# The first of four rows through all eight experts densely, with its convolution ahead of the dispatched experts

## The chip, the cores and the metric

The kernel runs on one core of a Trainium2 chip. The metric is the time of one execution in microseconds (us) on the device, the median of three runs. Engines: PE (TensorE, matrix products), DVE (VectorE), ACT (ScalarE), POOL (GpSimd, which also issues the indirect DMAs) and SP (SyncE, which issues the plain DMAs). Each runs its own instructions in the order in which they are written and waits on semaphores.

## The reference

The input x is 4 rows of 1024 tokens of 128 features, float32. Four blocks are added to x one after the other, each on a layer-normalised x: a selective scan over each row, a mixture of experts, a gated convolution along each row, and the same mixture again.

The mixture flattens the tokens to 4096 and sends each to one of 8 experts:

```python
logits = x @ Wr + br;  probs = softmax(logits);  gate = max(probs);  idx = argmax(probs)
mask = one_hot(idx, 8);  pos = cumsum(mask, axis=0) * mask
mask = mask * (pos < 512)                       # capacity 4096 / 8
combine = gate * mask * one_hot(pos, 512)       # also the dispatch: inputs are scaled by the gate
h = relu(einsum(dispatched x, W1) + b1);  eo = einsum(h, W2) + b2
out = sum over expert and slot of eo * combine
```

A token whose place is beyond its expert's capacity gets nothing. The convolution block multiplies two short-filtered streams of the normalised row, convolves the product along the row with a filter made by a small network, gates it and projects it with w_out.

## The kernel before

Tokens lie on partitions, 8 tiles of 128 to a row. The scan comes first (to about 218 us); its last row's sums are turned back to tokens by a "tail" that PE and ACT run among the first routing steps.

**Routing** (class Router) goes row by row. DVE takes statistics (L882), ACT the inverse deviations (L893, L895), DVE the choice (L959 to L985), ACT the probabilities (L990), PE counts places with triangular products (`count`, L998 to L1002), and DVE `place` (L1012 to L1030) writes for each token the slot to which it goes. The running count is carried from row to row, so rows are placed in order.

**Dispatch and experts.** `Router.scatter` (L1036) lets POOL issue one indirect DMA for each tile of 128 tokens, from x to slots in DRAM: 32 for four rows. SP waits for all of them (`Experts.sync`) and loads each expert's 512 slots. Scaling is by DVE for experts 0 to 2 (L1301), by ACT from 3 on (L1257); PE transposes (L1170, L1195), multiplies by w1 (L1176, L1202), ACT rectifies (L1249, L1271), PE multiplies by w2 (L1183, L1211), DVE adds (L1313, L1327), SP stores the replies. Then POOL gathers every token's row back with one indirect DMA for each tile (L1157), again 32.

**Convolution** (class Conv). For each row: DVE statistics, ACT deviations, normalisation (row one by DVE, L1490, in two halves; the others by ACT, L1504), PE transposes (L1062), ACT copies them (L1070), PE makes two streams (L1521), ACT takes them (L1529) and applies the first tap (L1538), DVE the other two (L1548), POOL multiplies the streams (L1561) and adds a bias to x (L1571), PE transposes and convolves (L1592), DVE gates (L1603, L1606), PE projects (L1611), DVE adds to x (L1619). Behind it follow the second routing's statistics, logits (L945), choice and place of that row. The filter's small network and its Toeplitz table (L1429 to L1469, L1416, L1437, L1452) are made once, between the routing and the experts.

**The order** of all this is written out by hand for each engine in `mixtures_and_conv`; every call below is one such step. On POOL the end is: bias of the fourth row, scatter of the first row (second layer), product of the fourth row, the other three rows' scatters, then the 32 indirect sends of the replies (L1348).

## Time and profile before

| | |
|---|---|
| median of three runs | 484.39 us (484.35 to 487.34) |
| profiled execution | 484.63 us, span 482.8 us |
| busy in the span | DVE 345.8 us (72%), POOL 309.3 (64%), PE 294.4 (61%), ACT 211.8 (44%) |
| first layer's scatters on POOL | 228.8 to 269.1 us |
| experts of the first layer on DVE | 273.6 to 303.2 us |
| gathers on POOL | 306.1 to 353.0 us |
| second layer's last scatter begins | 429.0 us |

The trace was taken on one execution of the program. Times in rows are microseconds from the start of the span. A row names the engine, the line of the kernel, the operation, what it writes and reads, and in brackets how long the engine had been idle and what ended that. A clock of 1.00 is TensorE at 2.4 GHz, 0.50 at 1.2 GHz. Matrix products of float32 appear as two passes each.

### The profile page before, as it was taken

The numbers are of one execution on the slowest core, as the hardware profiler recorded it, in microseconds if no ns is written. First come the engines' busy times: TensorE is split into PE (matmuls) and PEld (weight loads), VectorE is DVE, ScalarE is ACT, GpSimd is POOL, SyncE is SP. The second block draws the span as 40 slices with busy tenths as digits, with TensorE's granted clock in tenths as the row PEclk, the third lists the DMA queues.
The fourth block names the chain that finished last, engine by engine and source line by source line (L and its number), as shares of the span: only waits on it lengthen the run. The fifth ranks groups of instructions, "written<-read, shape, count | busy, mean of one in ns | idle before, by whom it ended". The sixth has DMA issues, their size and how long they took to land.

```text
span 482.8 us, 4946 instructions
## 1 busy us (share of the span) xinstructions
PE 294.4 (61%) x1327; PEld 153.9 (32%) x1327; DVE 345.8 (72%) x794; ACT 211.8 (44%) x346; POOL 309.3 (64%) x218
## 2 busy tenths in 40 slices
PE   3978755297895896896011278065887867207920
PEld 2333311040340340353010255023536756205510
DVE  4798679999999999997770267154598878407730
ACT  2787466245655555641110167043776411004910
POOL 2141139789999999993777200477874626744776
PEclk9988887577788687678555599566879979557975
DMA  7114212290010010010721334111120213123300
GB/s 198 38 66 132 66 65 65 76 376 39 0 45 0 0 45 1 0 45 1 228 80 61 113 89 148 56 50 38 40 64 0 79 44 95 58 88 88 109 29 13
DMA packets 29160, 34.12 MB, mean 71 GB/s; under 512 B 5489, under 2 KB 20863, under 8 KB 29133
## 3 DMA queue, kind: packets, MB, share of 16 engines
q1 hardware_dynamic: 24236, 25.39, 17.2%
q0 software_dynamic: 4096, 7.71, 5.2%
q10 hardware_dynamic: 800, 0.71, 0.5%
q8 instruction: 11, 0.18, 0.2%
q14 instruction: 17, 0.13, 0.1%
HBM read 14.43 MB, written 20.19 MB: 72 GB/s over the span
## 4 chain that ended last, share of the span: by engine, by line
DVE 25%; issue 24%; PE 21%; POOL 15%; ACT 7%; DMA 4%; DVEq 3%; ACTq 1%; POOLq 0%; SPq 0%
DVE states L825 13%; POOL x L1157 5%; ACT scaled L1257 3%; POOL slots L1036 3%; POOL out L1348 3%; POOL states L810 2%; PE ps L1195 2%; DVE stats L882 2%; PE ps L1611 2%; PE ps L548 1%; PE ps L575 1%; PE ps L1211 1%; PE ps L1592 1%; PE ps L691 1%; DMA x<-answers,put 1%
## 5 line engine op out<-in xcount | busy, mean ns | idle before, releaser
L810 POOL TENSOR_TENSOR states<-states,c_rows 128x1024 f32<-128x1024 f32 x60 | 144.4, 2446 | 22.9 <-DVE states L825 22.6
L825 DVE TENSOR_TENSOR_SCAN states<-ps,inp 128x1024 f32<-128x1024 f32 x64 | 140.5, 2261 | 0.4 <-ACT ps L786 0.4
L786 ACT ACTIVATE ps<-ps,bias_p,scale_p 128x1024 f32<-128x1024 f32 x64 | 74.9, 1177 | 64.5 <-PE ps L676 64.2
L1036 POOL DMA_INDIRECT slots<-x,put x64 | 62.7, 979 | 40.6 <-DVE put L1030 22.4
L676 PE MATMUL ps<-stack,sel 96*128 96x512 bf16 x128 | 49.7, 483 | 35.2 <-DVE states L825 35.0
L1157 POOL DMA_INDIRECT x<-answers,put x32 | 32.2, 1006 | 46.0 <-DMA answers<-reply 37.0
L1348 POOL DMA_INDIRECT out<-reply,home x32 | 32.0, 999 | 19.2 <-DVE reply L1327 11.6
L691 PE MATMUL ps<-states,red 128*32 128x512 f32 x256 | 41.6, 764 | 2.5 <-POOL states L810 2.5
L676 PEld LDWEIGHTS ps<-stack,sel 96*128 96x128 bf16 x128 | 8.8, 104 | 75.7 <-DVE states L825 64.7
L1301 DVE TENSOR_SCALAR scaled<-rows 128x128 f32<-128x128 f32 x24 | 6.5, 344 | 35.4 <-DMA rows<-slots 35.3
L882 DVE BATCH_NORM_STATS2 stats<-x 128x6 f32<-128x128 f32 x96 | 19.7, 276 | 14.1 <-DMA x<-answers,put 14.0
L1327 DVE SCALAR_TENSOR_TENSOR reply<-ps,rows,kept 128x128 f32<-128x128 f32 x64 | 18.6, 345 | 12.1 <-PE ps L1211 8.2
L1170 PE MATMUL ps<-const,scaled 128*128 128x128 f32 x8 | 3.1, 439 | 32.5 <-DVE scaled L1301 18.6
L1521 PE MATMUL ps<-c_xt,c_w_in 128*128 128x512 f32 x32 | 21.0, 799 | 3.2 <-ACT c_xt L1070 3.2
L1548 DVE SCALAR_TENSOR_TENSOR c_s<-c_u,c_w_tap,c_s 128x1024 f32<-128x1024 f32 (+1 forms) x20 | 20.6, 1071 | 2.8 <-ACT c_s L1538 2.5
L893 ACT ACTIVATE rstd<-spread 128x8 f32<-128x8 f32 (+1 forms) x13 | 2.7, 208 | 45.4 <-DVE neg_mean L888 45.4
L1592 PE MATMUL ps<-toep,c_vt 128*128 128x256 f32 (+1 forms) x72 | 17.5, 404 | 7.9 <-ACT c_vt L1070 7.9
L283 POOL TENSOR_TENSOR in_rstd<-in_spread,neg_half 128x4 f32<-128x4 f32 x8 | 8.2, 1029 | 18.0 <-DVE in_spread L428 18.0
L279 POOL TENSOR_TENSOR rest<-states,part 128x1024 f32<-128x1024 f32 x4 | 8.5, 2132 | 17.0 <-ACT part L351 17.0
L1313 DVE SCALAR_TENSOR_TENSOR kept<-b,rows 128x128 f32<-128x128 f32 x64 | 18.1, 344 | 0.6
L1211 PE MATMUL ps<-w,hidden 128*128 128x128 f32 x112 | 16.2, 288 | 3.1 <-ACT hidden L1271 3.1
L1592 PEld LDWEIGHTS ps<-toep,c_vt 128*128 128x128 f32 x72 | 14.5, 225 | 11.0 <-issue 8.9
(174 smaller groups left out, 606.3 us busy)
## 6 DMA issues: line engine op xcount, KB each, us to landing
slots<-zero SPq DMA_DIRECT2D x8, 528.0 KB
rows<-slots SPq DMA_DIRECT2D x16, 264.0 KB, 3.1
steps<-part SPq DMA_DIRECT2D x4, 768.0 KB, 3.3
stack<-steps SPq DMA_DIRECT2D x12, 256.0 KB, 4.0
answers<-x SPq DMA_DIRECT2D x4, 512.0 KB, 3.6
answers<-reply SPq DMA_DIRECT2D x8, 256.0 KB, 3.2
out<-x SPq DMA_DIRECT2D x4, 512.0 KB, 3.5
x<-in_x SPq DMA_DIRECT2D x3, 512.0 KB, 5.1
```

What stands on the lines that cost most here:

```text
L676: last = pe.matmul(bank(ps, slot(b, u) + q), sel[0:PARTS * QUARTER, (g % QG) * P:(g % QG + 1) * P], stack[:, g // QG, bass.ds(b * SEQ + q ...
L691: last = pe.matmul(ps[c * QUARTER:(c + 1) * QUARTER, (6 + q) * HALF:(7 + q) * HALF], red[:, r * QUARTER:(r + 1) * QUARTER], h[:, (QUARTERS ...
L786: act.activation(bank(ps, slot(b, u), 2), bank(ps, slot(b, u), 2), ACT.Exp, scale=m["scale_p"][:, group(u):group(u) + 1], bias=m["bias_p"] ...
L810: eng.tensor_tensor(h[:, u * SEQ:(u + 1) * SEQ], h[:, u * SEQ:(u + 1) * SEQ], c_rows[:, b * SEQ:(b + 1) * SEQ], ALU.mult).then_inc(done, 1)
L825: dve.tensor_tensor_scan(h[:, u * SEQ:(u + 1) * SEQ], bank(ps, slot(b, u), 2), inp[:, b * SEQ:(b + 1) * SEQ], 0.0, ALU.mult, ALU.add).then ...
L882: dve.bn_stats(m["stats"][:, first + i, :], m["x"][:, b * BT + first + i, 0:D])
L1036: pool.indirect_dma_start(out=m["slots"][n // BATCH], out_offset=bass.IndirectOffsetOnAxis(m["put"][:, b, i:i + 1], 0), in_=m["x"][:, b * ...
L1157: pool.indirect_dma_start(out=m["x"][:, b * BT + i, 0:D], out_offset=None, in_=m["answers"], in_offset=bass.IndirectOffsetOnAxis(m["put"][ ...
L1211: last = pe.matmul(ps[:, at + j * D:at + (j + 1) * D], m["hidden"][:, e % 2, j * P:(j + 1) * P], m["w2"][:, e, :], start=True, stop=True)
L1348: pool.indirect_dma_start(out=m["out"], out_offset=bass.IndirectOffsetOnAxis(m["home"][:, e, j:j + 1], 0), in_=m["reply"][:, e, j * D:(j + ...
L1521: pe.matmul(bank(self.ps, self.U + s), self.w_in[:, s, :], self.xt[:, b % 2, h * HALF:(h + 1) * HALF], start=True, stop=True).then_inc(sel ...
L1592: last = pe.matmul(self.ps[:, self.Y * HALF + y0 * P:self.Y * HALF + (y0 + n) * P], self.vt[:, b % 2, j * D:(j + 1) * D], self.toep[:, t0 ...
```

## The change

The first row (1024 tokens) isn't dispatched in the first layer any more. A new class `Dense` multiplies its normalised, gate-scaled and transposed tokens by w1 of every expert, 512 tokens at a time: 2 halves x 8 experts = 16 steps. A bf16 product with a table adds -2^100 to the columns of all tokens that aren't the expert's own, so that the rectifier gives zero for them; then w2 of all experts is added up in one PSUM bank, opened by a product with b2's rows. The sum of each half is turned back to tokens and DVE adds it, times the gate, to x.

The steps of Dense are threaded through the first layer's routing and the filter's network on PE and ACT. The first row's convolution up to its taps stands ahead of the experts, its products on POOL and its bias ahead of the gathers, the rest of it and its second routing right behind the experts. POOL scatters and gathers 24 tiles instead of 32. Weights are loaded during the scan, into memory that earlier stages have left; buffers of the first stage are laid out anew for that, and SP waits for the last of their readers. The order of rows two to four behind that is the old one, without the first row's steps.

The diff, cut to its core:

```diff
+        need(sp, inp_done, BATCH)
...
+                     (m["b1"][:, :], t["f_b1_t"]), (m["b2_rows"][:, :], t["f_b2"]), (m["b2"][:, :], t["f_b2"].rearrange("(o e) d -> o (e d)", o=1).broadcast_to([P, EXPERTS * D]))):
...
-        for b in range(BATCH):
+        for b in range(layer == 0, BATCH):
             sp.wait_ge(*self.router.scattered(layer * BATCH + b))
...
+        if (b, h) == (1, 0):
+            pool.wait_ge(m["stored"][0], 16 * (BATCH - 1))
             pool.wait_ge(self.kept_back, 16 * EXPERTS)
...
+class Dense:
...
+    LOW = 2.0 ** 100
+    HOT, TURN, HIDDEN, BACK = (1, 2), 3, 3, 6
+    SUM = (1, 5)
+    STEPS = 2 * EXPERTS
+    def mark(self, dve):
+        m = self.m
+        dve.tensor_scalar(m["total"][:, :], m["pos"][:, :], float(CAP), None, ALU.is_lt)
+        dve.drain()
+        dve.tensor_tensor(m["hot"][:, :, :], m["onehot"][:, 0, :, :], m["total"][:, :].rearrange("p (i o) -> p i o", o=1).broadcast_to([P, BT, EXPERTS]),
+                          ALU.mult).then_inc(self.hot, 1)
+    def prepare(self, dve):
+        ident = self.m["const"][0:EXPERTS, C_ID:C_ID + EXPERTS].rearrange("p (e o) -> p e o", o=1).broadcast_to([EXPERTS, EXPERTS, P])
+        dve.wait_ge(self.m["x_added"], 2 * BATCH + CREDIT)
+        dve.memset(self.minus[:, :], -1.0)
+        dve.tensor_scalar(self.pick[:, :, :], ident, self.LOW, None, ALU.mult).then_inc(self.picked, 1)
+    def finish(self, dve, h):
+        x = self.m["x"]
+        dve.wait_ge(self.m["first_stored"], 16)
+        dve.wait_ge(self.back_psum, h + 1 + CREDIT)
+        for i in range(HT):
+            tile, at = h * HT + i, (self.BACK + h) * HALF + i * D
+            last = dve.scalar_tensor_tensor(out=x[:, tile, 0:D], in0=self.ps[:, at:at + D], scalar=x[:, tile, GATE:GATE + 1], in1=x[:, tile, 0:D],
+                                            op0=ALU.mult, op1=ALU.add)
+        last.then_inc(self.done, 1)
+        dve.drain()
+    def normalize(self, act):
+        x = self.m["x"]
+        act.wait_ge(self.router.placed, 1 + CREDIT)
+        for i in range(BT):
+            act.activation(self.rows[:, i * D:(i + 1) * D], x[:, i, 0:D], ACT.Identity, scale=x[:, i, FACTOR:FACTOR + 1],
+                           bias=x[:, i, SHIFT:SHIFT + 1]).then_inc(self.normal, 1)
+    def turn(self, act):
+        for h in range(2):
+            act.wait_ge(self.rows_psum, h + 1 + CREDIT)
+            act.copy(self.rows_t[:, h * HALF:(h + 1) * HALF], bank(self.ps, self.TURN + h)).then_inc(self.turned, 1)
+    def take_marks(self, act):
+        act.wait_ge(self.hot_psum, 1 + CREDIT)
+        act.wait_ge(self.picked, 1 + CREDIT)
+        for h in range(2):
+            src, half = self.ps[0:EXPERTS, self.HOT[h] * HALF:(self.HOT[h] + 1) * HALF], slice(h * HALF, (h + 1) * HALF)
+            act.copy(self.hot_t[:, half], src)
+            act.activation(self.not_t[:, half], src, ACT.Identity, bias=self.minus[0:EXPERTS, 0:1]).then_inc(self.marked, 1)
+    def rectify(self, act, steps):
+        for s in steps:
+            e = s % EXPERTS
+            act.wait_ge(self.pre_psum, s + 1 + CREDIT)
+            need(act, self.added, s - 1)
+            act.activation(self.hidden[:, s % 2, :], bank(self.ps, self.HIDDEN + s % 2), ACT.Relu, bias=self.m["b1"][:, e:e + 1]).then_inc(self.passed, 1)
+    def take_sum(self, act, h):
+        act.wait_ge(self.added, (h + 1) * EXPERTS + CREDIT)
+        act.copy(self.sum[:, h * HALF:(h + 1) * HALF], bank(self.ps, self.SUM[h])).then_inc(self.taken, 1)
+    def first(self, pe, s):
+        h, e = divmod(s, EXPERTS)
+        half, at = slice(h * HALF, (h + 1) * HALF), bank(self.ps, self.HIDDEN + s % 2)
+        if s < 2:
+            pe.wait_ge(self.turned, 2 + CREDIT)
+        need(pe, self.passed, s - 1)
+        pe.matmul(at, self.m["w1"][:, e, :], self.rows_t[:, half], start=True, stop=False)
+        if s == 0:
+            pe.wait_ge(self.marked, 2 + CREDIT)
+        pe.matmul(at, self.pick[:, e, :], self.not_t[:, half], start=False, stop=True).then_inc(self.pre_psum, 1)
+        if e == 0:
+            pe.matmul(bank(self.ps, self.SUM[h]), self.m["b2_rows"][:, :], self.hot_t[:, half], start=True, stop=False)
+    def second(self, pe, s):
+        h, e = divmod(s, EXPERTS)
+        pe.wait_ge(self.passed, s + 1 + CREDIT)
+        pe.matmul(bank(self.ps, self.SUM[h]), self.m["w2"][:, e, :], self.hidden[:, s % 2, :], start=False, stop=e == EXPERTS - 1).then_inc(self.added, 1)
+    def steps(self, pe, begin, end):
+        for s in range(begin, end):
+            if s + 1 < self.STEPS:
+                self.first(pe, s + 1)
+            self.second(pe, s)
+    def turn_back(self, pe, h):
+        pe.wait_ge(self.taken, h + 1 + CREDIT)
+        for i in range(HT):
+            at = (self.BACK + h) * HALF + i * D
+            last = pe.transpose(self.ps[:, at:at + D], self.sum[:, h * HALF + i * P:h * HALF + (i + 1) * P], self.m["const"][:, C_ID:C_ID + P])
+        last.then_inc(self.back_psum, 1)
...
-            if b == 0:
-                self.normalize_first(dve, h)
+    def first_statistics(self, dve, h):
+        statistics(dve, self.m, 1, 0, h * HT, HT).then_inc(self.moments, 1)
+        self.normalize_first(dve, h)
...
+        load_weights(sp, m, t)
+        conv.load(sp)
         for b in range(BATCH):
             need(sp, m["x_added"], 2 * b + 2)
             store_rows(sp, m, 0, b)
-        load_weights(sp, m, t)
-        conv.load(sp)
         conv.filter_sync(sp)
...
@@ -1653,12 +1802,33 @@
         router.count(pe, 0)
         m["tail"]["logits"]()
         m["tail"]["back"]()
-        for b in range(1, BATCH):
-            router.count(pe, b)
-        conv.filter_tensor(pe)
+        dense.turn_marks(pe)
+        dense.turn_rows(pe)
+        router.count(pe, 1)
+        pe.wait_ge(m["weights_in"], 16 * 5)
+        dense.first(pe, 0)
+        dense.steps(pe, 0, 4)
+        conv.filter_begin(pe)
+        dense.steps(pe, 4, 6)
+        router.count(pe, 2)
+        dense.steps(pe, 6, 8)
+        conv.filter_middle(pe)
+        need(pe, m["x_added"], 2 * BATCH)
+        dense.turn_back(pe, 0)
+        dense.steps(pe, 8, 10)
+        conv.filter_end(pe)
+        dense.steps(pe, 10, 16)
+        router.count(pe, 3)
+        dense.turn_back(pe, 1)
+        conv.transpose_first(pe, 0)
+        conv.streams(pe, 0, 0)
         conv.toeplitz_tensor(pe)
+        conv.transpose_first(pe, 1)
+        conv.streams(pe, 0, 1)
+        need(pe, conv.u_done, conv.stream(0, 1, 1))
+        need(pe, conv.toep_done, 1)
+        pe.wait_ge(dense.done, 2 + CREDIT)
         experts.tensor(pe, 0)
         def normal_rows(b):
             conv.transpose(pe, b)
@@ -1675,24 +1845,18 @@
             router.transpose(pe, second(b), conv.x_done, b + 1)
             router.logits(pe, second(b))
-        for h in range(2):
-            conv.transpose_first(pe, h)
-            conv.streams(pe, 0, h)
-        for h in range(2):
-            conv.v_transpose(pe, 0, (h,))
-            conv.long_conv(pe, 0, (h,))
+        need(pe, experts.reply, experts.tiles(EXPERTS - 1))
+        convolve(0)
+        conv.output(pe, 0)
+        route(0)
         normal_rows(1)
+        router.count(pe, second(0))
         streams(1)
-        conv.output(pe, 0)
         normal_rows(2)
         streams(2)
         convolve(1)
-        router.transpose(pe, second(0), conv.x_done, 1)
         normal_rows(3)
-        router.logits(pe, second(0))
-        conv.streams(pe, 3, 0)
-        router.count(pe, second(0))
-        conv.streams(pe, 3, 1)
+        streams(3)
         conv.output(pe, 1)
         convolve(2)
...
         m["tail"]["take_sums"]()
         router.probabilities(act, 0)
         m["tail"]["take_logits"]()
+        dense.normalize(act)
         router.row_deviations(act, 1)
+        dense.turn(act)
+        router.probabilities(act, 1)
         m["tail"]["take_rows"]()
-        router.probabilities(act, 1)
-        for b in range(2, BATCH):
-            router.row_deviations(act, b)
-            router.probabilities(act, b)
-        conv.filter_scalar(act)
-        conv.toeplitz_scalar(act)
-        experts.scalar(act, 0)
+        dense.take_marks(act)
+        act.wait_ge(m["weights_in"], 16 * 5)
+        dense.rectify(act, range(0, 4))
+        router.row_deviations(act, 2)
+        conv.filter_abs(act)
+        dense.rectify(act, range(4, 6))
+        router.probabilities(act, 2)
+        dense.rectify(act, range(6, 8))
+        dense.take_sum(act, 0)
+        conv.filter_exp(act, 0)
+        dense.rectify(act, range(8, 9))
+        conv.filter_exp(act, 1)
+        conv.filter_decay(act)
+        dense.rectify(act, range(9, 13))
+        router.row_deviations(act, 3)
+        dense.rectify(act, range(13, 16))
+        router.probabilities(act, 3)
+        dense.take_sum(act, 1)
         conv.deviations(act, 0, 0)
         conv.copy(act, 0, (0,))
+        conv.toeplitz_scalar(act)
         conv.deviations(act, 0, 1)
         conv.take_streams(act, 0, 0)
         conv.first_tap(act, 0, 0)
         conv.copy(act, 0, (1,))
         conv.take_streams(act, 0, 1)
         conv.first_tap(act, 0, 1)
+        experts.scalar(act, 0)
+        conv.v_copy(act, 0)
+        router.copy(act, second(0))
+        router.row_deviations(act, second(0))
         conv.deviations(act, 1)
-        conv.v_copy(act, 0)
         conv.normalize(act, 1)
+        router.probabilities(act, second(0))
         conv.copy(act, 1)
...
+            if b == 0:
+                dense.mark(dve)
+            if b == 1:
+                dense.prepare(dve)
+            if b == 2:
+                conv.filter_vector(dve)
         need(dve, router.count_psum, BATCH)
         dve.memset(m["prior"][:, 0, :], 0.0)
-        conv.filter_vector(dve)
+        for h in range(2):
+            dense.finish(dve, h)
+            conv.first_statistics(dve, h)
+        conv.taps(dve, 0, 0)
+        conv.taps(dve, 0, 1)
         experts.vector(dve, 0)
-        conv.statistics(dve, 0)
-        conv.taps(dve, 0, 0)
+        def added(b):
+            conv.add(dve, b)
+            router.statistics(dve, second(b))
...
+        conv.gate_y(dve, 0)
+        added(0)
         conv.statistics(dve, 1)
-        conv.taps(dve, 0, 1)
         conv.shift(dve, 1)
-        conv.gate_y(dve, 0)
+        routed(0)
         conv.statistics(dve, 2)
         conv.shift(dve, 2)
         conv.taps(dve, 1)
...
-        conv.add(dve, 0)
         conv.statistics(dve, 3)
-        router.statistics(dve, second(0))
         conv.shift(dve, 3)
         conv.taps(dve, 2)
         conv.gate_y(dve, 1)
-        routed(0)
         added(1)
         conv.taps(dve, 3)
...
-        router.scatter(pool, 0)
         need(pool, m["x_added"], 2 * BATCH)
         conv.clear(pool)
         for b in range(1, BATCH):
             router.scatter(pool, b)
-        for b, h in ((0, 0), (0, 1), (1, 0), (1, 1)):
-            experts.gather(pool, b, h)
         conv.product(pool, 0, 0)
-        experts.gather(pool, 2, 0)
         conv.product(pool, 0, 1)
-        experts.gather(pool, 2, 1)
         conv.bias(pool, 0)
-        experts.gather(pool, 3, 0)
-        experts.gather(pool, 3, 1)
+        for b in range(1, BATCH):
+            for h in range(2):
+                experts.gather(pool, b, h)
         conv.product(pool, 1)
         conv.bias(pool, 1)
         conv.bias(pool, 2)
```

## Rows read from the trace of the kernel before

**Rows 1.** The page: the chain that ended last, share of the span by engine.

```profile
DVE 25%; issue 24%; PE 21%; POOL 15%; ACT 7%; DMA 4%; DVEq 3%; ACTq 1%; POOLq 0%; SPq 0%
```

**Rows 2.** Stretches: start:end and length, each engine's busy time, clock, DMA share, GB/s.

```profile
254.90:273.60 18.70, 1.22 (x2) 0.50 (x2) 0.00 (x0) 0.37 (x1) 10.84 (x12) 0.50 0.26 81
...
273.60:303.20 29.60, 23.60 (x118) 15.99 (x118) 21.53 (x76) 18.39 (x42) 0.00 (x0) 0.90 0.38 117
...
274.00:279.00 5.00, 4.78 (x20) 4.35 (x21) 3.58 (x14) 2.35 (x8) 0.00 (x0) 0.50 0.19 71
...
354.70:409.80 55.10, 40.42 (x257) 32.55 (x255) 45.89 (x148) 23.35 (x47) 30.29 (x22) 0.90 0.18 54
```

**Rows 3.** Timeline of the dispatch: start, length, engine, line, operation, idle before.

```profile
227.70 0.17 DVE L1030 TENSOR_TENSOR put<-offset,const 128x8 int32<-128x8 f32 x1
...
235.77 0.17 DVE L1030 TENSOR_TENSOR put<-offset,const 128x8 int32<-128x8 f32 x1
...
243.73 0.17 DVE L1030 TENSOR_TENSOR put<-offset,const 128x8 int32<-128x8 f32 x1
...
251.22 0.17 DVE L1030 TENSOR_TENSOR put<-offset,const 128x8 int32<-128x8 f32 x1
...
268.13 0.96 POOL L1036 DMA_INDIRECT slots<-x,put  x1 [0.30 <-issue]
...
273.61 2.14 DVE L1301 TENSOR_SCALAR scaled<-rows 128x128 f32<-128x128 f32 x8 [18.73 <-DMA rows<-slots]
```

**Rows 4.** POOL's groups by line over the dispatch and over the gathers.

```profile
L1036 POOL DMA_INDIRECT slots<-x,put x32 | 30.9, 965 | 16.7 <-issue 9.3 <-DVE put L1030 7.4
...
L1157 POOL DMA_INDIRECT x<-answers,put x32 | 32.2, 1006 | 46.0 <-DMA answers<-reply 37.0 <-issue 8.9
```

**Rows 5.** Timeline: the nearest rows for the prices of the new operations.

```profile
370.19 1.96 PE L1521 MATMUL ps<-c_xt,c_w_in 128*128 128x512 f32 x4
...
317.10 3.60 PE L1521 MATMUL ps<-c_xt,c_w_in 128*128 128x512 f32 x4 [0.73 <-ACT c_xt L1070]
...
213.07 0.60 PE L676 MATMUL ps<-stack,sel 96*128 96x512 bf16 x2
...
285.89 0.67 ACT L1271 ACTIVATE hidden<-ps,b 128x512 f32<-128x512 f32 x1
...
336.79 3.19 ACT L1504 ACTIVATE c_xn<-x,shift,rstd 128x128 f32<-128x128 f32 x8
...
381.55 5.03 DVE L1548 SCALAR_TENSOR_TENSOR c_s<-c_u,c_w_tap,c_s 128x1024 f32<-128x1024 f32 x4
```

**Rows 6.** Timeline: the third row's deviations, the filter's last step on DVE.

```profile
239.06 0.21 ACT L895 ACTIVATE rstd<-rstd 128x8 f32<-128x8 f32 x1
...
254.60 0.28 DVE L1469 TENSOR_TENSOR mlp_row<-ps,mlp_row 1x128 f32<-1x128 f32 x1 [0.75 <-PE ps L1433]
```

**Rows 7.** Timeline: first statistics and last taps of the first row's convolution.

```profile
312.43 0.87 DVE L882 BATCH_NORM_STATS2 stats<-x 128x6 f32<-128x128 f32 x4 [9.20 <-DMA x<-answers,put]
...
330.74 2.89 DVE L1548 SCALAR_TENSOR_TENSOR c_s<-c_u,c_w_tap,c_s 128x512 f32<-128x512 f32 x4
```

**Rows 8.** Timeline: last reply, first gather, first statistics of the fourth row.

```profile
302.10 1.12 DVE L1327 SCALAR_TENSOR_TENSOR reply<-ps,rows,kept 128x128 f32<-128x128 f32 x4 [0.44 <-PE ps L1211]
...
306.06 0.98 POOL L1157 DMA_INDIRECT x<-answers,put  x1 [36.97 <-DMA answers<-reply]
...
354.72 1.64 DVE L882 BATCH_NORM_STATS2 stats<-x 128x6 f32<-128x128 f32 x8 [0.21 <-DMA x<-answers,put]
```

**Rows 9.** Timeline: the fourth row's normalisation, the third's second placing, the last scatter.

```profile
363.06 3.20 ACT L1504 ACTIVATE c_xn<-x,shift,rstd 128x128 f32<-128x128 f32 x8
...
409.66 0.17 DVE L1030 TENSOR_TENSOR put<-offset,const 128x8 int32<-128x8 f32 x1
...
429.03 0.96 POOL L1036 DMA_INDIRECT slots<-x,put  x1 [0.31 <-issue]
```

More of the change, by code:

```diff
@@ L194, in project @@
     ident = const[:, C_ID:C_ID + P]
+    zero = sb("zero", [P, BT * WIDE])
+    part, rest = sb("part", [P, PARTS * SEQ], BF16), sb("rest", [P, SEQ])
+    dtu = sb("dtu", [P, SEQ])
     m["states"] = states = sb("states", [P, GROUPS * SEQ])
@@ L1353 @@
 class Conv:
     U, Y, OUT = 2, 4, 4
+    FILTER = 2
     PAD = TAPS - 1
@@ L1438, in toeplitz_tensor, with filter_abs, filter_exp, filter_decay @@
                   stop=True).then_inc(self.flip_psum, 1)
-    def filter_scalar(self, act):
+    def filter_abs(self, act):
         act.wait_ge(self.weights_in, self.n_weights)
         act.activation(self.row[:, 1, :], self.row[:, 0, :], ACT.Abs).then_inc(self.row_abs, 1)
-        for layer in range(2):
-            need(act, self.mlp, 2 * layer + 1)
-            act.activation(self.col[:, layer, 1:2], self.col[:, layer, 0:1], ACT.Exp, scale=-1.0).then_inc(self.mlp_exp, 1)
+    def filter_exp(self, act, layer):
+        need(act, self.mlp, 2 * layer + 1)
+        act.activation(self.col[:, layer, 1:2], self.col[:, layer, 0:1], ACT.Exp, scale=-1.0).then_inc(self.mlp_exp, 1)
+    def filter_decay(self, act):
         need(act, self.row_abs, 1)
@@ L1631, in mixtures_and_conv @@
     conv = Conv(plan, ps, m, t, tr, experts.got)
+    dense = Dense(plan, ps, m, router)
     second = lambda b: BATCH + b
@@ L1750, in _ @@
         conv.normalize(act, 3)
-        router.row_deviations(act, second(0))
-        router.copy(act, second(0))
         conv.copy(act, 3)
         conv.take_streams(act, 3, 0)
-        router.probabilities(act, second(0))
         conv.take_streams(act, 3, 1)
@@ L1803, in routed @@
             router.place(dve, second(b))
-        conv.add(dve, 0)
+        conv.gate_y(dve, 0)
+        added(0)
+        conv.statistics(dve, 1)
+        conv.shift(dve, 1)
+        routed(0)
+        conv.statistics(dve, 2)
+        conv.shift(dve, 2)
+        conv.taps(dve, 1)
         conv.statistics(dve, 3)
-        router.statistics(dve, second(0))
         conv.shift(dve, 3)
```

86 lines of the change are left out of this document (54 added, 32 removed).

## Prediction

> **What bounds the kernel now.** I read the chain of waits first: no engine owns it, DVE has 25% and POOL 15% [rows 1], so a cut is worth what the stage around it lets through. Next I read the stretches [rows 2]: between the filter's last DVE step and the first scaled tile (254.9 to 273.6 us) PE, ACT and DVE work 1.2, 0.4 and 0.0 us, and POOL alone is busy. That is the room the change wants to fill. The timeline of the dispatch says why [rows 3]: the four rows are placed at 227.9, 235.9, 243.9 and 251.4, and POOL's scatters, one queue, last until 269.1; the tiles are there at 273.6. One scatter costs (30.9 + 9.3)/32 = 1.26 us, one gather (32.2 + 8.9)/32 = 1.28, or 1.25 between undisturbed ones [rows 4]. So eight scatters fewer are 10.1 us and eight gathers fewer 10.0, if everything else stands still.
>
> **The dense row: its price.** A float32 product of 512 columns goes as two passes. Four passes take 1.96 us at the full clock, 0.43 apart, and 3.60 at the low one, 0.85 apart [rows 5]. A bf16 product is one pass: two take 0.60 with their tail [rows 5], 0.21 apart by the same clock. A step has w1 (0.85), the mask's bf16 pass (0.21) and w2 (0.85): 1.92 us warm, 3.85 cold. ACT's rectifier is 0.67 [rows 5] and fits beside it. Sixteen steps are 30.8 us, the two opening products with b2 another 1.7.
>
> A rule speaks for a much cheaper step: the Trainium skill, "TensorE: Matmul & The Clock Gate", section "Back-to-back issue gap", puts a sustained stream of 512-column matmuls at about 131 ns each; five of them would make a step 0.66 us. The rows above have 0.43, so the sum goes by the rows.
>
> **When it starts.** The first row's placing is unchanged (227.9). Eight ACT normalisations at 0.40 (eight in 3.19, [rows 5]) end at 231.1, beside DVE's two marking operations (0.5 us). These push the second row's placing from 235.9 to about 236.6. Only behind it does DVE write the mask table: 1024 elements wide, bounded by 0.17 us (eight elements, [rows 3]) and 1.26 (one of four operations of the same width, [rows 5]); I take 1.0, near the row of its width: 237.6. ACT waits for it, takes the marks in four 512-wide operations of the rectifier's length, less for a copy (2.5 us), and PE gets its first mask pass at 240.2.
>
> **How it runs.** PE is cold: at 274 to 279 it still had 0.50, and over 273.6 to 303.2 it had 0.90, so the low level lasted 5.9 us there [rows 2]. Five cold microseconds cost 2.5 here. PE also waits inside: 1.7 us for the filter's first layer (its ACT step stands behind the first half's sum), 0.7 for turning back four tiles, 0.9 for the counts and filter products. 240.2 + 30.8 + 1.7 + 2.5 + 3.3 = 278.5; followed step by step, where some of these overlap, 278.0.
>
> **What is queued behind it.** ACT works in program order, and the third row's deviations stand behind rectifier 3 (249.8 by these steps), though their moments are there at 240.5. From deviations to placed is 4.6 us (239.3 to 243.9, [rows 3, 6]), but the row's probabilities stand behind rectifier 5 and its count on PE behind step 5: placed at 257.9, not 243.9. POOL, done with the second row's scatters at 247.3, idles 10.6 us. Then DVE enters the filter, which used to end 3.5 us after the fourth placing (251.4 to 254.9, [rows 3, 6]); now each layer waits for an ACT or PE step threaded through the dense loop: it leaves at 268.1. Only then come the fourth row's statistics (270.9), deviations (behind rectifier 12, 271.8), probabilities (behind rectifier 15, 277.5) and count (behind step 15, 278.4). Placed at 280.1, scattered by 290.5, tiles at 295.0, against 269.1 and 273.6. The saved ten microseconds of scatter buy nothing here; the wait for the last placing is 21 us longer.
>
> **The first row's convolution ahead of the experts.** On DVE the two residual sums, statistics, normalisations and both halves' taps stand ahead of the experts' first scaling. Before, first statistics to last tap took 312.43 to 333.63, 21.2 us, with 5 us between the halves' arrivals and another row's statistics (2.6) in it [rows 7]. Now the halves follow at once, but the residual sums (1.1 each) come in, PE is cold again after five idle microseconds (four passes 3.6, [rows 5]), and ACT's Toeplitz copy sits between the halves behind PE's first streams. I make it 280.2 to 302.0. That is past the tiles' 295.0, so this chain, not the scatter, sets the experts: 302.0 against 273.6, **+28.4**. They keep their 29.6 us [rows 2]: last reply 331.6 against 303.2 [rows 8].
>
> **The gathers.** POOL began 2.8 us after the last reply [rows 8]: 334.4 now. Twenty-four at 1.25, with POOL's products and bias of row one already done, end at 364.4; the last row lands 1.6 later at 365.8 (rows two and three at 345.8, 355.8), against 354.7 [rows 8]: **+11.1**. So 17.3 us come back between experts and last landing: ten from the eight gathers, seven from POOL's own work among them.
>
> **The tail.** Row one's product with the filter, output, sum and statistics fill 331.6 to 346.0 while row two is gathered. Row two: statistics and deviations until 349.6, then ACT normalises. ACT's normalisations were 13.1 us apart over two rows (336.79 to 363.06, [rows 5, 9]); without row one's share I count 12.2: row four at 374.1, **+11.0**. From there to its taps took 18.5 us (381.55, [rows 5]), in it row one's routing, 6 us on DVE, and its logits, 1.9 on PE. Now those are done early: sums and statistics of row two end at 388.0, **+6.5**. The rest stands in the old order: product, convolution, output; the third row's placing, 409.8 before [rows 9], goes to 416.3, then 16 scatters (the last began at 429.0, [rows 9]), experts and sends as before.
>
> **At no cost.** The weight loads on SP's queue (17, and one new of 4 KB) move ahead of the row stores, into the scan, where SP only waits; without that cover ACT would meet them at its first rectifier, at 240. SP's new wait on the last input product ends in the scan's first row. The reordered buffers change no instruction of the scan. POOL's second scatter now waits for the last rows' sums, there at 234.4, before its placing.
>
> **The sum.** The profiled execution took 484.63 us, 1.8 around its span and 0.24 over the median of the three runs. +21.4 for the last placing and scatter and +7.0 for the convolution's front make +28.4; -17.3 for the gathers; -4.6 for the routing of row one. 484.6 + 6.5 = **491.1**; against the median 490.9. I say 491.
>
> **Rivals.** About 1% (4.8 us) is what a measurement here can tell from no change.
>
> *No difference*: PE stays at 2.4 GHz where I have it cold, at the dense start (2.5 us) and in the convolution's front (2.5): 486. For it: the clock stayed up through shorter gaps; against it: both places follow idle time like that ahead of 274 [rows 2]. Chance 0.28.
>
> *Faster, by the tail*: DVE had 45.9 us of work in the 55.1 between the last landing and 409.8 [rows 2]. Some 8 us of it belong to row one and go. If its waits shrank to nothing, the third placing would be at 365.8 + 38 = 403.8 and the time 478.6. It decides where DVE waits under 6 us in all; I count 12, most of it for first taps and for row two's output. Chance 0.13.
>
> *Faster, by the dense loop*: PE passes so dense that ACT sets the pace, 0.75 a step with its handover. The loop is 16 x 1.17 = 18.7 us shorter: 472. The figure of the Trainium skill's section named above would make it so; the rows of the same shape say no. Chance 0.05.
>
> *Much slower*: PE never leaves the low level in the dense loop since it waits too often: 14 further steps at 1.93 more, 27 us: 518. Against it: PE is busy nine tenths there, as in 273.6 to 303.2, where it rose. Chance 0.05.
>
> **The numbers.** The forecast has 0.49. Its own bounds: the +11.0 at row four's normalisation might not shrink at all (495.6), with two or three microseconds of waits that I have not seen on top (498); or the loop and front are both better by my cold terms (486, the first rival). The range 478 to 498 leaves out the loop's two rivals and part of the tail's. Faster 0.13 + 0.05 = 0.18, same 0.28, slower 0.49 + 0.05 = 0.54.
>
> **What would show it.** Right: mask passes from about 240, w2 passes until about 278, 1.9 us a step; POOL idle twice in the dispatch, some 10 and 12 us; the first scaling of a tile near 302, after the last of row one's taps; the last landing near 366; 16 scatters that end near 436. Wrong: the fourth row placed before 270; the experts beginning before 295; DVE without waits after the last landing, which would put the last scatter at 425 or earlier.

## The result, and the profile after

The changed kernel takes 496.67 us (median of 10 runs, 495.63 to 501.84) against 484.33 for the kernel before (10 runs): ratio 1.033, 95% interval 1.028 to 1.039. The ratio compares the means of the fast runs alone; the medians are 2.5% apart. The forecast was 491.0, 6.6 more than the 484.39 of the three runs before. The medians rose by 12.3: the direction was right, the size too small.

One thing has to be taken out first. In each profile here the scan begins either near 60 or near 65 us, with the clock of the stage ahead of it (30 to 60 us): the profile before had 0.83 there and 65.55, the profile after 1.00 and 60.41. So the times below are counted from the end of the first row's placing (227.87 before, 222.17 after), and the loss so counted is larger than the medians say. Each kernel has one profile. In four of them that are alike up to the end of the dense loop (after, pool_later, front_behind, after_wait) this end lies 54.4 to 55.6 us behind the first placing, so differences of about 1 us are not read.

The third second-layer placing, behind which all goes as before (71.3 us to the last instruction in both), comes at 199.3 us instead of 182.0: **+17.3**, where the forecast had 188.4, +6.5. By legs:

| us | before | forecast | after |
|---|---|---|---|
| first placing to first scaled tile | 45.7 | 74.1 | 79.5 |
| to the last reply | 29.6 | 29.6 | 32.0 |
| to row four's landing | 51.5 | 34.2 | 35.7 |
| to the third second-layer placing | 55.1 | 50.5 | 52.1 |

The page's chain after, which answers to [rows 1]. Its shares add up to about half the span, so only the order within it is read: PE is first now, DVE was before.

```profile
PE 22%; DVE 7%; POOL 7%; ACT 6%; issue 5%; DMA 3%; DVEq 2%; ACTq 0%; POOLq 0%; SPq 0%
PE ps L1474 4%; PE ps L1669 3%; PE ps L1464 3%; POOL slots L1050 3%; ACT scaled L1271 3%; POOL out L1362 3%; PE ps L1225 2%; PE ps L1209 2%; POOL x L1171 2%; DVE c_s L1696 1%; DMA rows<-slots 1%; PE ps L1076 1%; PE ps L1740 1%; PE ps L1759 1%; PE ps L1467 1%
```

L1464 and L1474 are the dense products. The stretches that answer to [rows 2]: the dense loop, filter's end to first scaling, the experts, row four's landing to the third placing.

```profile
234.69:277.76 43.07, 41.66 (x107) 14.32 (x108) 9.76 (x57) 13.06 (x27) 13.40 (x14) 0.93 0.08 27
265.95:301.64 35.69, 22.46 (x58) 8.64 (x56) 18.68 (x81) 11.96 (x24) 8.98 (x9) 0.77 0.16 49
301.64:333.63 31.99, 23.66 (x118) 15.65 (x118) 24.47 (x77) 18.68 (x42) 3.56 (x2) 0.88 0.31 92
369.38:421.48 52.10, 39.59 (x225) 30.68 (x224) 41.81 (x111) 22.30 (x43) 31.95 (x22) 0.86 0.15 47
```

PE is busy 41.7 of 43.1 us: its own work is the loop's pace, not a wait. The dispatch, answering to [rows 3]: placings 23 and 25 us apart instead of 8, and the scaling of eight tiles takes 5.15 us (before 2.14) beside POOL.

```profile
222.00 0.17 DVE L1044 TENSOR_TENSOR put<-offset,const 128x8 int32<-128x8 f32 x1
231.58 0.17 DVE L1044 TENSOR_TENSOR put<-offset,const 128x8 int32<-128x8 f32 x1
254.62 0.17 DVE L1044 TENSOR_TENSOR put<-offset,const 128x8 int32<-128x8 f32 x1
279.87 0.17 DVE L1044 TENSOR_TENSOR put<-offset,const 128x8 int32<-128x8 f32 x1
...
301.64 5.15 DVE L1315 TENSOR_SCALAR scaled<-rows 128x128 f32<-128x128 f32 x8
301.86 1.26 POOL L1709 TENSOR_TENSOR c_v<-c_s 128x512 f32<-128x512 f32 x1 [5.17 <-DVE c_s L1696]
303.08 2.34 POOL L1719 TENSOR_TENSOR x<-x,c_b_out 128x1024 f32<-128x1024 f32 x1
```

A step of the loop on PE:

```profile
243.40 1.02 PE L1464 MATMUL ps<-d_rows_t,w 128*128 128x512 f32 x2
244.35 0.39 PE L1467 MATMUL ps<-d_not_t,d_pick 8*128 8x512 bf16 x1
244.66 1.13 PE L1474 MATMUL ps<-d_hidden,w 128*128 128x512 f32 x2
245.63 0.59 PE L1464 MATMUL ps<-d_rows_t,w 128*128 128x512 f32 x1
```

Read the starts: w1 0.95, mask 0.31, w2 0.97: 2.23 us, not 1.92. Where the 0.31 us lie is seen in single passes, and in the step that opens the second half's sum with b2's rows (L1469, float32, 8 rows of the array like the mask; w1 and w2 use 128):

```profile
245.20 0.59 PE L1474 MATMUL ps<-d_hidden,w 128*128 128x512 f32 x1
...
255.70 0.59 PE L1464 MATMUL ps<-d_rows_t,w 128*128 128x512 f32 x1
256.22 0.38 PE L1467 MATMUL ps<-d_not_t,d_pick 8*128 8x512 bf16 x1
256.45 1.02 PE L1469 MATMUL ps<-d_hot_t,b_rows 8*128 8x512 f32 x2
257.39 0.70 PE L1474 MATMUL ps<-d_hidden,w 128*128 128x512 f32 x1
```

From w2's second pass to w1 (245.20 to 245.63) it is 0.43 us, as between two passes of one product, though the weights change. From the mask to b2's rows it is 0.23, though weights and type change. What costs more is the mask beside a product with 128 rows: 0.52 from w1's last pass to the mask instead of 0.43, 0.31 from the mask to w2 instead of 0.22, and 0.54 between w2's two passes (244.66 to 245.20). These three, 0.09 to 0.11 each, make up nearly all of the 0.31 us.

### The profile page after: what moved, and what is told of

It is laid out like the page before. It is cut to its first block, busy times and chain, and to the rows that moved or that the text cites. A ratio compares the mean times of both kernels' runs of the same rounds, so it can differ in the third digit from the quotient of the medians.

```text
span 494.6 us, 5228 instructions
## 1 busy us (share of the span) xinstructions
PE 338.1 (68%) x1435; PEld 172.6 (35%) x1435; DVE 351.9 (71%) x806; ACT 229.6 (46%) x378; POOL 294.1 (59%) x202
## 4 chain that ended last, share of the span: by engine, by line
PE 22%; DVE 7%; POOL 7%; ACT 6%; issue 5%; DMA 3%; DVEq 2%; ACTq 0%; POOLq 0%; SPq 0%
PE ps L1474 4%; PE ps L1669 3%; PE ps L1464 3%; POOL slots L1050 3%; ACT scaled L1271 3%; POOL out L1362 3%; PE ps L1225 2%; PE ps L1209 2%; POOL x L1171 2%; DVE c_s L1696 1%; DMA rows<-slots 1%; PE ps L1076 1%; PE ps L1740 1%; PE ps L1759 1%; PE ps L1467 1%
## 5 line engine op out<-in xcount | busy, mean ns | idle before, releaser
L1050 POOL DMA_INDIRECT slots<-x,put x56 | 55.7, 995 | 55.8 <-DVE put L1044 40.4
L1171 POOL DMA_INDIRECT x<-answers,put x24 | 24.2, 1009 | 38.0 <-DMA answers<-reply 31.0
L1362 POOL DMA_INDIRECT out<-reply,home x32 | 31.6, 989 | 19.5 <-DVE reply L1341 12.2
L693 PE MATMUL ps<-states,red 128*32 128x512 f32 x256 | 38.1, 707 | 3.5 <-POOL states L812 3.5
L678 PEld LDWEIGHTS ps<-stack,sel 96*128 96x128 bf16 x128 | 9.5, 107 | 73.2 <-DVE states L827 66.6
L1669 PE MATMUL ps<-c_xt,c_w_in 128*128 128x512 f32 x32 | 23.1, 874 | 2.6 <-ACT c_xt L1084 2.6
L1437 ACT ACTIVATE d_hidden<-ps,b 128x512 f32<-128x512 f32 x16 | 11.0, 686 | 24.8 <-PE ps L1467 24.1
L1315 DVE TENSOR_SCALAR scaled<-rows 128x128 f32<-128x128 f32 x24 | 9.6, 470 | 17.1 <-DMA rows<-slots 16.9
L1709 POOL TENSOR_TENSOR c_v<-c_s 128x1024 f32<-128x1024 f32 (+1 forms) x5 | 9.6, 1921 | 18.1 <-DVE c_s L1696 18.1
L1474 PE MATMUL ps<-d_hidden,w 128*128 128x512 f32 x32 | 18.5, 665 | 0.0
```

Source lines behind the costliest of these rows:

```text
L678: last = pe.matmul(bank(ps, slot(b, u) + q), sel[0:PARTS * QUARTER, (g % QG) * P:(g % QG + 1) * P], stack[:, g // QG, bass.ds(b * SEQ + q ...
L693: last = pe.matmul(ps[c * QUARTER:(c + 1) * QUARTER, (6 + q) * HALF:(7 + q) * HALF], red[:, r * QUARTER:(r + 1) * QUARTER], h[:, (QUARTERS ...
L1050: pool.indirect_dma_start(out=m["slots"][n // BATCH], out_offset=bass.IndirectOffsetOnAxis(m["put"][:, b, i:i + 1], 0), in_=m["x"][:, b * ...
L1171: pool.indirect_dma_start(out=m["x"][:, b * BT + i, 0:D], out_offset=None, in_=m["answers"], in_offset=bass.IndirectOffsetOnAxis(m["put"][ ...
L1362: pool.indirect_dma_start(out=m["out"], out_offset=bass.IndirectOffsetOnAxis(m["home"][:, e, j:j + 1], 0), in_=m["reply"][:, e, j * D:(j + ...
L1474: pe.matmul(bank(self.ps, self.SUM[h]), self.m["w2"][:, e, :], self.hidden[:, s % 2, :], start=False, stop=e == EXPERTS - 1).then_inc(self ...
```

## Experiments

"Scaling", "reply" and "placing" are the first scaled tile, the last reply and the third second-layer placing, in us after the first row's placing. The medians mix both beginnings of the scan, in other shares for each kernel, so the argument goes by these three.

**1. early_loads**: before, with the buffers' order and the early loads of the change only.

```diff
+        load_weights(sp, m, t)
+        conv.load(sp)
         for b in range(BATCH):
             need(sp, m["x_added"], 2 * b + 2)
             store_rows(sp, m, 0, b)
-        load_weights(sp, m, t)
-        conv.load(sp)
```

> The kernel before with one part of the change alone: the reordered buffers and the weight loads ahead of the row stores (without the new 4 KB load). Theory: this part moves nothing, as the prediction had it: within 1% of the kernel before, 479 to 488 us, first scatter still at 222 to 228 us. Rival: the buffers' places or the early loads are what makes the scan begin 5 us earlier in the profile after than in the profile before; then this kernel would be 5 us faster than the kernel before in every run, about 479.

482.31 (479.24 to 483.93, 10 runs), ratio 1.005 (1.000 to 1.010); scaling 45.9, reply 75.4, placing 181.9, as before. Its scan began at 59.96 with a clock of 1.00. By the placing this part costs nothing. A scan near 65 is in profiles of either layout; one near 60 only in profiles of the new one, though the runs of the kernel before fall into two groups too (478.5 to 480.6 and 484.3 to 488.0). Whether the layout makes the early beginning more frequent is not shown.

**2. mask_twice**: what a product costs.

```diff
+        pe.matmul(at, self.pick[:, e, :], self.not_t[:, half], start=False, stop=False)
         pe.matmul(at, self.pick[:, e, :], self.not_t[:, half], start=False, stop=True)...
```

> The changed kernel with the mask's bf16 pass issued twice a step (the sum stays as negative, so the result is the same). Theory A: a product in the dense loop costs its passes and about 0.1 us on top, because its weights aren't loaded while the product before it runs: a step goes from 2.23 to 2.54 us, sixteen steps give 5.0 us, all of it on the path: 501.7 us where the changed kernel has 496.7. Rival B: the 0.31 us that a step has over its passes is one handover a step between PE and ACT: 2.44 us a step, 3.4 us in all, 500.1. Rival C: the dense loop does not set the end: 496.7.

505.2 (4 runs), ratio 1.045 (1.036 to 1.055). PE's timeline:

```profile
277.24 0.38 PE L1467 MATMUL ps<-d_not_t,d_pick 8*128 8x512 bf16 x1
277.47 0.37 PE L1468 MATMUL ps<-d_not_t,d_pick 8*128 8x512 bf16 x1
277.77 1.12 PE L1475 MATMUL ps<-d_hidden,w 128*128 128x512 f32 x2
278.74 1.02 PE L1464 MATMUL ps<-d_rows_t,w 128*128 128x512 f32 x2
279.69 0.38 PE L1467 MATMUL ps<-d_not_t,d_pick 8*128 8x512 bf16 x1
```

The second mask pass starts 0.23 us after the first, w2 0.30 after it, and the step is 2.45 us. That is B's size, without B's handover: PE has no idle time in these rows. A's rule, 0.1 us on every product, is out: the second mask pass pays nothing, nor does w1 behind w2 in the rows above. The 0.1 us stand at the borders between the 8 rows of the mask and the 128 of its neighbours. The scaling came at 84.1 and the placing at 205.5, 4.6 and 6.2 later than in the changed kernel, so the loop is on the path (C is out). The loop got 5.2 us longer, 1.7 more than 16 x 0.22: here PE stayed at 1.2 GHz for the loop's first 10 us, in the changed kernel for 6.3.

**3. pool_later**: POOL's share in the experts.

```diff
+        need(pool, experts.scaled, experts.by_vector(experts.EARLY - 1))
         conv.product(pool, 0, 1)
         conv.bias(pool, 0)
```

> The changed kernel with POOL's second half product and bias of row one held until DVE has scaled its last tiles for the experts. Theory A: POOL's two operations slow DVE's scalings (eight took 5.15 us, before 2.13), and that is why the experts took 32.0 us and not 29.6: they take 29.6 again and the whole is 2.4 us shorter, 494.3. Rival B: the scalings are slow because rows arrive late or the clock is low: they stay at 5 us, the experts at 32.0, the time at 496.7.

496.14 (4 runs), ratio 1.026 (1.017 to 1.035). The scaling:

```profile
306.01 2.13 DVE L1315 TENSOR_SCALAR scaled<-rows 128x128 f32<-128x128 f32 x8
```

Scaling 79.0, reply 109.4 (changed kernel 111.5), placing 198.0 (199.3). A's mechanism is shown; of its 2.4 us the experts got 1.6 and the placing 1.3, little more than profiles of like code differ by, and the total can't tell that from nothing.

**4 to 6. The two orders, apart and together.** front_behind puts row one's front behind the experts, with the tail in the old order:

```diff
         for h in range(2):
             dense.finish(dve, h)
-            conv.first_statistics(dve, h)
-        conv.taps(dve, 0, 0)
-        conv.taps(dve, 0, 1)
         experts.vector(dve, 0)
+        conv.first_statistics(dve, 0)
+        ...
```

> The changed kernel with one part undone: row one's statistics, streams and taps stand behind the experts again, and the work after them is in the order of the kernel before. Theory A (the prediction's: the fourth row's placing and its scatter are almost as late as the front was): the experts begin near 294 instead of 302, the last landing is near 360 instead of 369, and the end 6 us earlier, 490.5. Rival B: the front no longer fits beside 24 gathers: what the experts gain is lost in the tail, 496 or more. Rival C: the front alone caused the loss: experts near 273 and 480 or less.

routing_ahead takes the third and fourth row's routing out of the dense loop's end:

```diff
-        dense.steps(pe, 0, 4) ... dense.steps(pe, 4, 6); router.count(pe, 2) ... router.count(pe, 3)
+        dense.steps(pe, 0, 2); router.count(pe, 2); dense.steps(pe, 2, 6); router.count(pe, 3) ...
-            if b == 2:
+            if b == 3:
                 conv.filter_vector(dve)
```

> The changed kernel with the third and fourth row's deviations, probabilities and counts placed early in the dense loop (behind steps 1 and 5) and the filter behind the fourth row's placing. Counted from the first row's placing, the fourth was at 57.9 us and is at about 29 then, and the scatters end near 39. Theory A (dense loop, residual sums and row one's front are one chain that sets the experts, the late routing is only beside it): the first scaling stays at 77 to 80 us after the first placing, the time at 494 to 497. Rival B: the late routing is what holds the experts: the first scaling comes at 45 to 50 us, the time falls to 480 or less.

both_orders has both edits:

> The changed kernel with the routing early (as above) and row one's front behind the experts (in the old order). Theory A: the experts wait for the dense loop and the residual sums alone, so the first scaling comes 61 to 63 us after the first placing (79.5 in the changed kernel, 45.7 before); the work behind the last reply goes as in the run with the front behind alone, where it gave back 11 us from the last reply to the third second-layer placing; so that placing is near 191 us after the first (199.3 in the changed kernel, 182.0 before) and the time near 488. Rival B: the tail is held by something else and the time stays at 496.

| | routing late: scaling, placing | routing early: scaling, placing |
|---|---|---|
| front ahead | 79.5, 199.3 (changed kernel) | 71.1, 193.3 (routing_ahead) |
| front behind | 71.0, 199.6 (front_behind) | 57.9, 186.9 (both_orders) |

Medians: front_behind 499.22, routing_ahead 489.96 (ratio 1.020, 1.011 to 1.029), both_orders 484.80 (10 runs, 1.008, 1.004 to 1.013). For front_behind B holds: 8.5 us won at the scaling are all given back. For routing_ahead neither: the fourth placing came at 32.0, yet the experts moved by 8.4, since the sum and statistics of row one's first half no longer stand behind that placing on DVE: they run 43.4 us after the first placing instead of 57.8, and then wait 10.1 for ACT's deviations, which stand behind the rectifiers. both_orders came 3 us earlier at the scaling than A had, 4 earlier at the placing and 3 in time.

**7. no_dense**: both_orders without a dense operation (row one goes on without a reply).

```diff
-        dense.first(pe, 0); dense.steps(...); dense.rectify(...); dense.finish(...); ...
```

> both_orders with every dense operation left out: row one gets no reply of the first mixture at all (its rows go on as they were), three rows are dispatched. What it tells is what the eight scatters and gathers fewer are worth if the dense row cost nothing. Counted from the first row's placing: the scatters end near 39 to 43, so the experts begin at 43.5 to 47.5 (before 45.7). Theory A (what the experts and the work behind them measured in both_orders holds: 29.5 us of experts, 99.8 from the last reply to the third second-layer placing): that placing is at 173 to 177 (before 182.0) and the time 474 to 478, so the whole idea has 5 to 9 us to win. Rival B: the tail is ready later than the rows anyway, placing 181 or later and the time as before, 483.

468.97 (4 runs), ratio 0.969 (0.964 to 0.974); scaling 43.3, reply 73.2, placing 173.6. The placing is where A put it, the time lower still (this scan began at 58.99): eight scatters and gathers fewer are worth 8.4 us at the placing, if the row costs nothing.

**8 to 11. Less of the loop ahead of the experts.** split runs steps 8 to 15 behind the experts:

```diff
-        dense.steps(pe, 8, 10) ... dense.steps(pe, 10, 16)
         experts.tensor(pe, 0)
+        dense.first(pe, 8); dense.steps(pe, 8, 16); dense.turn_back(pe, 1)
```

> As both_orders, but only the first half of row one goes densely ahead of the experts (eight steps, with its own front in the room that was idle), the second half behind the experts, beside the gathers. Theory A: the experts begin 46 to 50 us after the first placing, almost as before; the second half's eight steps and its front then stand behind the last reply, so that row one's last tap ends near 112 us (before: 105.8) while the rows land by 113: third second-layer placing 180 to 188, time 482 to 490. Rival B: the early landing counts and row one does not: placing near 170, time 472.

491.69 (4 runs), scaling 51.3, placing 192.9: worse than both_orders, and past A's 188. Row one's last tap ended at 116.9. half_row dispatches that second half instead (28 scatters and gathers):

```diff
-    STEPS = 2 * EXPERTS
+    STEPS = EXPERTS
-        for i in range(BT):
+        for i in range(BT) if n else range(HT, BT):
```

> As split, but only the first half of row one goes densely, and its second half is dispatched to the experts as before (28 scatters and gathers). Theory A: the loop of eight steps fits into the room ahead of the experts, which begin 46 to 48 us after the first placing (before 45.7); 4 gathers fewer are 5 us: third second-layer placing at 177 to 180 us (before 182.0), time 478 to 481 where the kernel before has 483. Rival B: clock or waits eat it, 484 or more.

487.6 (4 runs: 479.7, and three from 487.6 to 488.0, one of them the profiled one, whose scan began at 65.18); scaling 50.3, placing 185.0. A is out by both; B's 484 can't be judged by times that lie so far apart, but the placing is no better than before's 182.0. half_row_late and half_front each move one piece of row one's front. In half_row_late POOL's first product also goes two gathers later:

```diff
-        conv.taps(dve, 0, 0)
         experts.vector(dve, 0)
+        conv.taps(dve, 0, 0)
```

> half_row with the taps of row one's first half behind the experts' first operations instead of ahead of them. Theory A (in half_row the experts waited for those taps, from 46.3 when the rows were there to 50.3): first scaling 46 to 47 us after the first placing, last reply near 76, gathers from 79; third second-layer placing 175 to 180 (half_row 185.0, before 182.0), time 476 to 480 against 483 before. Rival B: what half_row lost it lost behind the last reply (its rows landed as early as before, and the placing was 3 us later): then 484 or more.

478.82 (6 runs), ratio 0.990 (0.985 to 0.994). The experts begin at 46.1, as A has it, but the reply is at 77.9 and the placing at 182.8, level with before's 182.0: neither theory, by the placing. The better median is no gain of the changed part, then: in its profile the scan began at 59.99.

> both_orders with the first half of row one's statistics and streams beside the dense loop's end instead of behind the experts; taps and second half behind the experts. Theory A (in both_orders row one's front behind the last reply, 20 us long, sets the tail): the experts begin at 58 to 60 as in both_orders, the last tap of row one ends near 102 instead of 107, the third second-layer placing near 182 instead of 186.9, time 480 to 483. Rival B: the rows' landing and POOL set it: no change from both_orders, 485.

486.98 (4 runs), scaling 57.8, last tap 111.5, placing 190.6: neither. PE and ACT now do the added front first, so ACT's first copy for the experts begins 4.6 us behind the scaling instead of 1.0 (both_orders), their replies end at 90.5 instead of 87.1, and the placing is later by as much.

**12 to 14. POOL's bias in the tail.** In half_row_late the normalisation of row four came 16.8 us after row three's. Its timeline shows why:

```profile
347.58 4.66 POOL L1720 TENSOR_TENSOR x<-x,c_b_out 128x1024 f32<-128x1024 f32 x2
349.45 2.82 DVE L901 TENSOR_SCALAR spread<-moments 128x8 f32<-128x8 f32 x1
352.38 0.21 ACT L907 ACTIVATE rstd<-spread 128x8 f32<-128x8 f32 x1 [3.82 <-DVE neg_mean L902]
```

A DVE operation of 0.17 us ends with POOL's, and ACT's queue stands behind it. (It took 2.9 to 3.0 in front_behind, both_orders, no_dense, half_row and half_front too.) The edit, in three kernels:

```diff
+        need(pool, conv.shifted, 3)
         conv.bias(pool, 1)
```

> The changed kernel, where POOL holds the convolution's bias of rows two and three until DVE has written row four's shifts. Theory A (POOL's bias stretches small DVE operations beside it, in the changed kernel 0.17 us to 2.36 and 1.69, and through row four's deviations delays ACT's normalisation of row four): the two operations are back at 0.17, the normalisations of row three and four are 12 to 13 us apart instead of 13.7, the third second-layer placing 1 to 2 us earlier than 199.3 after the first, time 495. Rival B: ACT waits for row three's streams anyway: 13.7 and 496.7 as before, or a little longer since the bias is now late.

> The kernel before with the same wait on POOL. There the stretched operation was 1.06 us (0.17 alone). Theory A: it is 0.17 again, the row-four normalisation and the third second-layer placing come 0 to 1 us earlier (182.0 after the first), time 482 to 483. Rival B: the bias is late for the sums that need it, 484 or more.

> half_row_late with the same wait on POOL. There one DVE operation of 0.17 us took 2.82 beside the bias, ACT waited 3.82 for its result, and row four's normalisation began 16.8 us after row three's (13.8 in the kernel before). Theory A: 13.5 to 14 us apart, the third second-layer placing at 179 to 180.5 (half_row_late 182.8, before 182.0), time 475 to 477. Rival B: another wait takes the place, 182 or more and 479.

after_wait 498.70 (4 runs), placing 198.8; before_wait 487.85 (12 runs), ratio 1.008 (1.003 to 1.012), placing 186.1; half_row_wait 481.81 (12 runs), 1.001 (0.997 to 1.006), placing 184.4. The small operation is 0.17 in all three and half_row_wait's two normalisations are 13.9 apart; yet B holds each time. In after_wait nothing moved (normalisations 12.8 and 13.5 apart), in the other two the placing came later, 186.1 against 182.0 and 184.4 against 182.8. The bias now lies beside the taps, here in before_wait, 8.37 us where they took 5.04 before:

```profile
359.34 5.66 POOL L1571 TENSOR_TENSOR x<-x,c_b_out 128x1024 f32<-128x1024 f32 x2 [4.23 <-DVE shift L1496]
360.26 8.37 DVE L1548 SCALAR_TENSOR_TENSOR c_s<-c_u,c_w_tap,c_s 128x1024 f32<-128x1024 f32 x4 [1.01 <-ACT c_s L1538]
```

The same taps in the kernel before:

```profile
361.12 5.04 DVE L1548 SCALAR_TENSOR_TENSOR c_s<-c_u,c_w_tap,c_s 128x1024 f32<-128x1024 f32 x4 [0.18 <-ACT c_s L1538]
```

## Why the forecast fell short

**Where the 17.3 us come from.** The placing went 182.0 before, 173.6 with three rows and nothing dense, 186.9 with the dense loop, 193.3 with the front ahead (and the tail's order that goes with it), 199.3 with the late routing: -8.4, +13.3, +6.4, +6.0. Taken out in another order, the last two differ (12.7 for the routing, -0.3 for the front): each hides behind the other.

**The step that failed: "1.92 us warm".** It measured 2.23: the sum gave the mask's pass 0.21 us, and between products of 128 rows it cost 0.52. By estimate (the first two steps ran at the low level) 16 x 0.31 is 5.0 of the 5.4 us by which the first scaling came later than forecast (loop 43.1 us, forecast 37.8). The start was right (first mask pass at 12.5, forecast 12.3, though 11.4 in the eight other profiles with the whole row), and so was the front's length (21.6, forecast 21.8); POOL's two waits came as told, 13 and 15 us long for 10.6 and 12. The trace before had a hint of it, no more. Eight passes at 342.06, two streams whose weights change from product to product, last 3.79 to the next start:

```profile
342.06 3.95 PE L1521 MATMUL ps<-c_xt,c_w_in 128*128 128x512 f32 x8 [0.29 <-ACT c_xt L1070]
345.85 1.39 PE L1611 MATMUL ps<-c_w_out,c_z 128*128 128x128 f32 x11
```

That is 0.95 a product, where the sum has 0.85 from the distance of a product's own two passes; by 0.95 a step would be 2.11. But five of these eight distances are 0.43, some of them over a change of weights; the other three are the first pass's (0.53) and two around the start of the third product (0.60 and 0.50). None of these passes has 8 rows beside 128, so the mask's price could not be read there. The rule of the rival dense loop at ACT's pace is out as well: the Trainium skill, "TensorE: Matmul & The Clock Gate", section "Back-to-back issue gap", has about 131 ns for a 512-column matmul in a sustained stream. This trace does not agree: no float32 product of the loop came under 0.95 us and no bf16 pass under 0.22.

**"They keep their 29.6 us"** failed by 2.4. The front ahead brought POOL's product and bias beside DVE's scaling; pool_later shows it for 1.6 of the 2.4. I had listed POOL's work of row one as done early and free.

**The gathers** took 1.5 more than forecast: two of the 24 ran long (1.87 and 1.51 instead of 1.0). Not tried further. (The forecast itself slips by 0.2 here: 364.4 and 1.6 are 366.0.)

**The cadence of 12.2 us** was 12.9 and 13.7. I had taken row one's share out of 13.1; before, the two gaps were 12.5 and 13.8, and without row one's work they are no shorter, so it did not set them. after_wait says it isn't POOL's bias. Row three's streams take 6.2 us here, at the low level in part:

```profile
365.32 3.18 ACT L1652 ACTIVATE c_xn<-x,shift,rstd 128x128 f32<-128x128 f32 x8
...
369.01 6.21 PE L1669 MATMUL ps<-c_xt,c_w_in 128*128 128x512 f32 x8
...
379.05 1.27 ACT L1652 ACTIVATE c_xn<-x,shift,rstd 128x128 f32<-128x128 f32 x3
```

Normalise, streams, first taps, normalise again is one chain; that the clock makes its length is read, not tried.

The sum of the four misses is 5.4 + 2.4 + 1.5 + 1.6 = 10.9, all of 199.3 - 188.4. The rivals: PE was not warm at the loop's start (0.50 until about 241), so "no difference" had its condition wrong; "the tail" is refuted, since it still took 52.1 us. "Much slower" did not come, the loop had 0.93; its argument took PE for nine tenths busy from 273.6 to 303.2, where [rows 2] has 23.6 of 29.6 us and 0.90 is the clock.

No kernel here in which row one still gets its reply beats the one before by what it does to this part: half_row_late, the nearest, is level with it.

## To carry to other kernels

Price a step of products from rows with the same shapes in the same order, not pass by pass: here a pass with 8 rows cost 0.22 us behind its like and 0.52 between products with 128. Where no row has that order, say so in the range. Work put into an idle stretch of one engine has to be followed through every queue it enters: here the idle 18.7 us were real, but the loop was 43 us long, and what it delayed (13.3) together with the routing queued in it (6.0) took more than twice what the dispatch saved (8.4). A move that "costs nothing" on POOL is to be checked for the DVE operations that will run beside it.

## What the runs showed of the hardware

Beside a POOL operation on two SBUF tensors, some of DVE's operations wait rather than slow down: 0.17 became 2.82 and ended at 352.27, POOL's bias at 352.23. Not all do: eight BATCH_NORM_STATS2 just ahead of it, beside POOL's product and the same bias, took 1.65 (1.64 in the kernel before). The Trainium skill, "SBUF — State Buffer", section "Who interferes with whom", says that whichever of the two starts first holds the shared ports for its whole instruction; the trace agrees, for the small scalings and for the taps with two SBUF inputs (8.37 against 5.04). The operation that took 2.82 goes beyond it: it began at 349.45, ahead of POOL's second bias (349.89), and still waited for that one to end.

On PE at the high level (2.4 GHz), 512-column passes follow each other after 0.43 us (float32) or 0.23 (bf16), also where the weights change (w2 to w1, mask to b2's rows). A change between 8 and 128 rows cost 0.1 us more, in either order, and the first float32 pass with 128 rows behind the mask another 0.1. The loads of weights differ there as well: w1's first load is recorded from 245.20, a pass ahead of its use, the mask's and w2's first from 244.35 and 244.66, with their own pass. That the rows decide it and not something that goes with them is read from the one opening product in each of three profiles (after, mask_twice, both_orders), not tried.

PE's clock ahead of the scan takes one of two courses in the profiles (at 30 to 60 us 0.83 or 0.84, or 0.97 to 1.00), and the scan begins near 65 or near 60 us.
